# Edge tiles of two phases of a transformer kernel placed in the block loop between them

**Profile.** How to read it: one execution, slowest core, us unless ns; L and a number is a source line. 1 busy time by engine, 2 the same in 40 slices (tenths; PEclk the granted TensorE clock), 3 DMA queues, 4 the chain that set the end, 5 groups by cost and what they waited for, 6 DMA issues and landing times.

```text
span 5948.6 us, 146596 instructions
## 1 busy us (share of the span) xinstructions
PE 5705.0 (96%) x58112; PEld 2673.0 (45%) x58112; DVE 4144.9 (70%) x10780; ACT 3456.8 (58%) x6980; POOL 914.9 (15%) x1873
## 2 busy tenths in 40 slices
PE   8999999999999999996999999999999999999985
PEld 3444444444444444432444444444444444444432
DVE  6878787887888878884666666666666666666633
ACT  4666766676766667663455555555555555555532
POOL 2222222222222222220000000000000000000000
PEclk9999999999999999998999999999999999999987
DMA  3323333333333333322000000000000000000004
GB/s 71 55 51 69 57 66 54 63 56 59 63 52 70 53 66 56 60 50 68 11 8 15 11 11 15 8 15 11 15 29 8 15 11 11 15 8 15 11 29 148
DMA packets 137129, 232.17 MB, mean 39 GB/s; under 512 B 40476, under 2 KB 40604, under 8 KB 135680
## 3 DMA queue, kind: packets, MB, share of 16 engines
q1 hardware_dynamic: 136448, 222.83, 18.1%
HBM read 53.86 MB, written 33.55 MB: 15 GB/s over the span
## 4 chain that ended last, share of the span: by engine, by line
PE 82%; ACT 6%; issue 6%; DVE 3%; DMA 2%; POOL 1%; SPq 0%; POOLq 0%; ACTq 0%; DVEq 0%
PE ps L548 22%; PE ps L677 13%; PE ps L780 12%; PE ps L919 6%; PE ps L949 5%; PE ps L936 5%; PE ps L846 5%; PE ps L866 4%; PE ps L854 4%; ACT pt L1190 3%; PE ps L886 2%; PE ps L824 1%; PE ps L833 1%; DMA xc<-between_phases 1%; DMA xa<-between_phases 1%
## 5 line engine op out<-in xcount | busy, mean ns | idle before, releaser
L1190 ACT ACTIVATE pt<-ps 128x1024 f32<-128x1024 f32 (+7 forms) x2048 | 1237.5, 653 | 616.8 <-PE ps L548 460.4
L677 PE MATMUL ps<-pt,va 128*32 128x512 f32 (+3 forms) x3072 | 1225.0, 487 | 17.9 <-POOL pt L1968 17.9
L677 PE MATMUL ps<-pt,ones 128*32 128x512 f32 (+3 forms) x6144 | 1234.7, 488 | 0.0
L677 PE MATMUL ps<-pt,vs 128*32 128x512 f32 (+3 forms) x3072 | 1228.3, 488 | 0.0
L1552 DVE CUSTOM_DVE_ANT_0 junk<-ps,causal 128x128 bf16<-128x128 f32 (+3 forms) x2048 | 978.5, 488 | 307.4 <-PE ps L548 291.6
L548 PE MATMUL ps<-kt,qt 96*32 96x512 bf16 (+3 forms) x12288 | 1016.2, 329 | 35.3 <-DVE mc L1552 16.1
L548 PE MATMUL ps<-qt,kt 98*32 98x512 bf16 (+3 forms) x12288 | 834.9, 328 | 22.1 <-ACT pt L1190 21.2
L1556 DVE TENSOR_REDUCE mc<-ps 128x1 f32<-128x512 f32 x1024 | 706.7, 690 | 156.4 <-PE ps L548 125.9
L780 PE MATMUL ps<-wqkv,xs 128*128 128x512 f32 x1536 | 786.1, 621 | 13.8 <-DMA wqkv<-in_wqkv 13.8
L1968 POOL TENSOR_SCALAR_AFFINE_SELECT pt<-pt 128x256 f32<-128x256 f32 x1024 | 459.6, 449 | 1945.0 <-ACT pt L1190 1943.5
L1315 ACT ACTIVATE sm<-sm,mxw 128x256 f32<-128x256 f32 (+1 forms) x1024 | 495.5, 485 | 336.6 <-DVE mxw L1735 336.2
(11 more groups left out here) (147 smaller groups left out, 8543.1 us busy)
## 6 DMA issues: line engine op xcount, KB each, us to landing
qt<-part SPq DMA_DIRECT2D x768, 64.0 KB, 2.4
kt<-part SPq DMA_DIRECT2D x768, 64.0 KB, 2.5
ya<-wy SPq DMA_DIRECT2D x128, 128.0 KB, 2.3
yb<-wy SPq DMA_DIRECT2D x128, 128.0 KB, 2.3
xs<-between_phases SPq DMA_DIRECT2D x32, 512.0 KB, 3.8
between_phases<-xo SPq DMA_DIRECT2D x32, 512.0 KB, 2.8
xt<-in_x SPq DMA_DIRECT2D x16, 512.0 KB, 6.2
between_phases<-z SPq DMA_DIRECT2D x16, 512.0 KB, 2.8
```

Source lines behind the costliest of these rows:

```text
L677: mmi = pe.matmul(ps[32 * q:32 * q + 32, 4 + half, lo - half * 512:hi - half * 512], w, probs(kb)[:, i, lo - first(kb):hi - first(kb)], st ...
L1190: act.activation(probs(kb)[:, i, kb * P - first(kb):1024 - first(kb)], ps[:, 2 * i:2 * i + 2, :].rearrange("p a q -> p (a q)")[:, kb * P:1 ...
```

**Starting point.**

| what | before |
|---|---|
| median of 3 runs | 5952.23 us (5951.93 to 5953.47) |
| profiled execution | 5950.61 us, its span 5948.6 us |
| TensorE busy | 5705.0 us, 96% |
| VectorE busy | 4144.9 us, 70% |
| ScalarE busy | 3456.8 us, 58% |
| GpSimd busy | 914.9 us, 15% |
| DMA moved in the span | 232.17 MB |
| 1024 elements on VectorE (add, subtract, multiply) | 1.22 us |
| Square of 1024, Ln of 512, Exp of 512 on ScalarE | 1.04, 0.69, 0.63 us |
| sum of 2 x 512 on GpSimd | 1.27 us |

**Computes.**

```
x = layernorm(x + differential_attention(x))      # 16 heads, causal, two softmaxes a head
y = x
for l in range(2):                                # two layers
    y = y + local_attention(shift(y)) @ wo        # 8 heads, windows of 128 tokens
    y = y + gated_mlp(layernorm(shift(y)))        # 682 hidden
out = layernorm(x + y)
```

**Patch.** The second phase's first loads are issued three heads before the end of the first phase, into buffers laid over operands that are no longer read; the window masks are made during the last head but one. The last sequence's output projection, residual sum, mean, variance and normalisation (`tail_out`, `tail_mean`, `tail_variance` and the functions with `_z`) run in the slots of the second phase's first four windows. The third pass is taken out: in the second layer the result of a half stays on the chip, the first phase's tile is loaded into `xf`, and sum, mean, variance and normalisation of a half are done beside the next half, its two mean matmuls in PSUM bank 6. The last but one and the last half are done in the tail. The two channels' tiles are summed on GpSimd before each mean matmul, so that a mean takes one matmul where the third pass took two.

```diff
+            def load_second_phase():
+
+                for u in range(UNROLL):
+                    sp.wait_ge(op_ready[u], sent(12 * ALL // UNROLL))
+                for half in range(2):
+                    sp.wait_ge(stored[half], sent(1))
+                load(0, 0)
+                fill(wqkv[0], "wqkv", 0, wq_ready[0])
+                sp.dma_start(scl[:], d["scl"]).then_inc(tab_ready, 16)
+                sp.dma_start(tabs[1][:], d["tabc"]).then_inc(tab_ready, 16)
+                load(0, 1)
 
...
+                if g == ALL - 3:
+                    load_second_phase()
...
+            def load_first(m):
+
+                n = m - FIRST
+                b, half = divmod(n, 2)
+                if n:
+                    sp.wait_ge(storedf, sent(n))
+                sp.dma_start(xf[:, :, :],
+                             d["sx"][b, :, :, half * 512:half * 512 + 512].rearrange("c p t -> p c t")).then_inc(xf_ready, 16)
+
+            def store_last(m):
+                n = m - FIRST
+                b, half = divmod(n, 2)
+                sp.wait_ge(last_done, done(n + 1))
+                sp.dma_start(d["out"][b, :, :, half * 512:half * 512 + 512].rearrange("c p t -> p c t"),
+                             xf[:, :, :]).then_inc(storedf, 16)
+
+            def hand_over(m):
+
+                if m < FIRST:
+                    store(m)
+                    return
+                if m > FIRST:
+                    store_last(m - 1)
+                load_first(m)
 
             def store(m):
...
+            def tail_out(n, f):
+                b, oc, half = nb - 1, n % 2, n // 2
+                if f == 0 and n == 1:
+                    pe.wait_ge(vt_done, done(1))
+                if f == 0 and n == 2:
+                    pe.wait_ge(lv_done, done(b * 2 + 1))
+                if f == 0 and n == 3:
+                    pe.wait_ge(vt_done, done(2))
+                pe.wait_ge(yn_done, done(b * 4 + f + 1))
+                mmi = pe.matmul(ps[:, TAIL_BANK[n], :], wc[:, f, oc * P:(oc + 1) * P],
+                                ya[:, f, half * 512:half * 512 + 512], start=f == 0, stop=f == 3)
+                if f == 3:
+                    mmi.then_inc(out_full, 1)
+
+            def tail_mean(half, c):
+                if c == 0:
+                    pe.wait_ge(z_done, done((nb - 1) * 4 + 2 * half + 2))
+                mmi = pe.matmul(ps[:, TAIL_MEAN[half], :], mean_w[:], z[:, c, half * 512:half * 512 + 512],
+                                start=c == 0, stop=c == 1)
+                if c == 1:
+                    mmi.then_inc(mean_full, 1)
+
+            def tail_variance(half, c):
+                if c == 0:
+                    pe.wait_ge(sq_done, done((nb - 1) * 2 + half + 1))
+                mmi = pe.matmul(ps[:, TAIL_VAR[half], :], mean_w[:], rest[:, c, :], start=c == 0, stop=c == 1)
+                if c == 1:
+                    mmi.then_inc(var_full, 1)
 
             def project(W, n, bank, kc):
...
@@ values(W, kc)
                     pe.wait_ge(vt_done, done(W))
+                    if W == 0:
+                        pe.wait_ge(max_free, done(SLOTS_ALL))
+                    if W == 1:
+                        pe.wait_ge(cen_done, done((nb - 1) * 2 + 1))
+                    if W == 2:
+                        pe.wait_ge(cen_done, done((nb - 1) * 2 + 2))
+                    if W == 3:
+                        pe.wait_ge(lv_done, done((nb - 1) * 2 + 2))
...
@@ weigh(W, hp), hp == 0
+                    n_last = half_of(W) - 1 - FIRST
+                    if n_last >= 0 and W % 4 == 1:
+                        pe.wait_ge(lc_done, done(n_last + 1))
+                    if n_last >= 0 and W % 4 == 2:
+                        pe.wait_ge(ll_done, done(n_last + 1))
...
+            def final_mean(m, W):
+                n = m - FIRST
+                if n < 0:
+                    return
+                pe.wait_ge(xfc_sum, done(n + 1))
+                pe.wait_ge(o_read, done(W))
+                pe.matmul(ps[:, 6, :], mean_w[:], bothf[:, 0, :], start=True, stop=True).then_inc(lm_full, 1)
+
+            def final_variance(m, W):
+                n = m - FIRST
+                if n < 0:
+                    return
+                pe.wait_ge(lqc_sum, done(n + 1))
+                pe.wait_ge(o_read, done(W))
+                pe.wait_ge(lc_done, done(n + 1))
+                pe.matmul(ps[:, 6, :], mean_w[:], bothf[:, 1, :], start=True, stop=True).then_inc(lvar_full, 1)
+
             def gate(m, j, beside, kcs=(0, 1)):
...
@@ gate(m, j, ...), m < 0
+                    for kc in kcs:
+                        if j < 4:
+                            tail_out(2 + j // 2, j % 2 * 2 + kc)
+                        if j == 4:
+                            tail_mean(1, kc)
...
@@ attend(W), W % 4 == 1
                     transpose_p(W, 1)
+                    final_mean(m - 1, W)
                     scores(W, 3)
...
@@ attend(W), W % 4 == 2
                     values(W, 1)
+                    final_variance(m - 1, W)
                     scores(W, 2)
...
@@ tail
+            final_mean(m - 1, LAST)
             mean(m)
+            final_variance(m - 1, LAST)
             variance(m)
...
+            final_mean(m, LAST)
+            final_variance(m, LAST)
...
+            def final_squares(m):
+                n = m - FIRST
+                if n < 0:
+                    return
+                act.wait_ge(lc_done, done(n + 1))
+                act.wait_ge(lqc_sum, done(n))
+                act.activation(sqx[:, :, :], xf[:, :, :], ACT.Square).then_inc(lq_done, 1)
+
+            def final_inverse(m):
+                n = m - FIRST
+                if n < 0:
+                    return
+                act.wait_ge(lvar_full, done(n + 1))
+                act.wait_ge(last_done, done(n))
+                act.activation(rlx[:, :], ps[:, 6, :], ACT.Ln, bias=eps_c[:, 0:1]).then_inc(ll_done, 1)
+                act.wait_ge(ll_done, done(n + 1))
+                act.activation(rlx[:, :], rlx[:, :], ACT.Exp, scale=-0.5).then_inc(lr_done, 1)
 
...
@@ VectorE, after its loop over the heads
-            normalise(ALL - 1)
-            J = nb * 4 - 1
-            sum_group(J)
-            for half in range(2):
-                half_statistics(J, half)
-            statistics(J)
-            over_time(J)
-            for n in range(4):
-                add_x(nb - 1, n, n)
-            for half in range(2):
-                centre(nb - 1, half, 4 + half)
-            for half in range(2):
-                divide(nb - 1, half)
-            dve.wait_ge(k2_ready, done(4))
+            dve.wait_ge(k2_ready, done(3))
             dve.wait_ge(tab_ready, sent(2))
...
+            normalise_head(ALL - 1)
             dve.wait_ge(tab_done, done(LAYERS))
...
+            def final_add(m):
+                n = m - FIRST
+                if n < 0:
+                    return
+                dve.wait_ge(xo_done, done(2 * m + 2))
+                dve.wait_ge(xf_ready, sent(n + 1))
+                dve.tensor_tensor(xf[:, :, :], xo[:, :, :], xf[:, :, :], ALU.add).then_inc(xf_sum, 1)
+
+            def final_centre(m):
+                n = m - FIRST
+                if n < 0:
+                    return
+                dve.wait_ge(lm_full, done(n + 1))
+                dve.tensor_tensor(xf[:, :, :], xf[:, :, :], ps[:, 6, :].unsqueeze(1).broadcast_to([P, 2, 512]),
+                                  ALU.subtract).then_inc(lc_done, 1)
+
+            def final_normalise(m):
+                n = m - FIRST
+                if n < 0:
+                    return
+                dve.wait_ge(lr_done, done(n + 1))
+                dve.tensor_tensor(xf[:, :, :], xf[:, :, :], rlx[:, :].unsqueeze(1).broadcast_to([P, 2, 512]),
+                                  ALU.mult).then_inc(last_done, 1)
...
+            J = nb * 4 - 1
             norms(0)
             rotate_own(0)
             rotate_other(0)
+            sum_group(J)
+            for half in range(2):
+                half_statistics(J, half)
+            statistics(J)
             combine(0)
+            over_time(J)
             for W in range(LAST):
...
+            final_add(m - 1)
             residual(m, 0)
             residual(m, 1)
+            final_centre(m - 1)
             centre(m)
+            final_normalise(m - 1)
             divide(m)
             for j in range(HB):
                 gated(m, j)
...
-            four(0, 0, True)
-            with dve.Fori(1, nb // 2) as q:
-                four(dve.snap(q * 4), q, False)
-            centre_unit(nb * 2 - 1, 3)
-            divide_unit(nb * 2 - 2, 2)
-            divide_unit(nb * 2 - 1, 3)
+            final_add(m)
+            final_centre(m)
+            final_normalise(m)
...
+            def final_channels(m):
+                n = m - FIRST
+                if n < 0:
+                    return
+                pool.wait_ge(xf_sum, done(n + 1))
+                pool.wait_ge(lm_full, done(n))
```

(181 more changed lines are left out.)

129 lines of the change are left out of this document (65 added, 64 removed).

**After the run.** The edit saved 2.6% of the run time.

The changed kernel takes 5797.78 us (median of 4 runs, 5795.40 to 5801.55) against 5952.53 us before (here the median of 4 runs): a ratio of 0.9741 (95% interval 0.9725 to 0.9756). The profiled execution took 5798.98 us, its span 5797.2 us, 151.4 us less than that of before.

What follows compares the result with a forecast made beforehand. TensorE was taken as the bound between the two edges, 2793 of 2800 us busy, with chains of waits at the edges. From 5952 us, 115 at the end and 32 in the middle came off: 5805 us, range 5785 to 5835.

Steps and rivals of the forecast that it cites:

- the third pass's chain: Behind the last feed-forward output: the 168 us pass over sixteen tiles, paced by load, sum and store, loses 147 us.
- one tile's chain and its store: Behind the last feed-forward output: one tile's chain, from add to store, stays and takes 16 us with hand-overs.
- The price in the second layer: Second layer: fifteen tiles each add 1.7 us of TensorE matmuls (26 us) and 0.4 us of waits (6 us).
- The second to last tile in the tail: Serial tail at the end: finishing the tile before the last one there delays the tail by an estimated 5 us.
- The boundary: Between the phases: projections start at 2703, transposes about 2720.5, 38.5 us earlier; less 6 us, net 32 us.
- The filling of the slots: Second phase's first four blocks: 21 us of moved TensorE matmuls fill empty feed-forward slots, charged at 6 us.
- The way to slower: Second layer: TensorE stands out some 10 us for each of fifteen tiles, 153 us, giving about 5958 us; slower 0.02.

**Why the prediction held, and which of its terms were off.**

The forecast was 5805 us (5785 to 5835), the measured time 5797.8. It said that the last pass costs its whole span because nothing runs beside it, and that its work costs little between the second layer's matmuls; and that at the boundary of the phases the tail's chain and the loads can be hidden.

**Main cause: the third pass's chain is gone.** Behind the last feed-forward output there were 168.2 us, in which TensorE was busy for 89 us at 0.75 of its clock; now there are 16.35 us, one tile's chain and its store (forecast: 16). That the 16 came out is partly luck: its two mean matmuls took 2.07 us each where 0.9 was forecast, with TensorE granted 0.58 of its clock in this stretch, and the hand-overs between engines took 0.5 us in all where 2.3 were allowed. With the third pass alone put back the kernel took 5924.6 us, only 33 us less than before on that chip; so of the 155 us some 122 (154.8 less 33.0, each against the kernel of before on its own chip) come from this half of the change, its price in the second layer already paid (127 if the two times, from different chips, are subtracted). The forecast had the pass paced by load, sum and store. The loads were indeed 82 us of its chain, but taking them out of it did not shorten the pass: with the addition and the multiplication of a tile exchanged on VectorE, its 51 us of waits for loads vanished, waits for TensorE and ScalarE took their place, and the kernel was 8 us slower. No engine was busy for more than 89 of the 168 us, and it is the turn-taking that the change took out.

**The price in the second layer** was forecast as 1.7 us of TensorE and 0.4 us of waits for each of fifteen tiles, 32 us. It was 2.29 us in each of fourteen blocks (a block is four windows, the distance between two feed-forward outputs), 32.0 us; the fifteenth tile falls into the tail, and the forecast had charged it in both places, so that the equal sums are partly luck. TensorE's busy time rose by 1.98 us a block: from the start of a final tile's mean matmul to the next matmul the trace has 0.95 us, and there are two. The rest is a wait of 0.3 us, once a block and absent before, for a gated product of the feed-forward part that VectorE makes a little later. With both mean matmuls of a tile doubled a block grew by another 1.72 us: on an engine that is busy for 95.66 of 95.97 us a matmul costs its own 0.86 us. The Trainium skill, FP8 and Floating Point Precision, TensorE Precision Notes, has true fp32 as four passes through the array; the trace agrees, since 0.86 us for 512 columns are four times 512 cycles at the granted 2.4 GHz.

**The second to last tile in the tail** was the term that was mis-sized most: forecast 5 us, measured 0.6 (from the last but one output to the last 57.58 us, before 56.98). TensorE was busy for 46.9 us of this stretch, before 43.9, so the tile's two matmuls went into time in which it had stood, and the tile's other operations beside them. In the experiments the stretch took from 55.8 us, with this tile in it, to 58.4 us, with its mean matmuls doubled, so that 0.6 us is within what it varies.

**The boundary** was forecast as 38.5 us at the second phase's first transposes less 6 us for the matmuls that fill the empty slots: 32 us. The sum came out at 32.0, but with errors that cancel. The forecast had the second phase's projections start at 2703 us, where it put the end of the last head's matmuls. The head's last matmuls ended at 2705 already before the change, the last head ended 5.6 us later after it, and the projections started at 2710.6; the transposes came 34.8 us earlier. Of the 5.6 us, 1.9 were there before the changed part began, and 3.7 are VectorE's scaling of the rotation tables, now beside GpSimd's masks of the last head. With the scaling left out the last head took 13.14 us, as before (13.13), in place of 16.88. The Trainium skill, SBUF — State Buffer, "SBUF: two separate sides", says that a VectorE instruction with two SBUF inputs and a GpSimd one that reads SBUF exclude each other for a whole instruction; by that rule each mask waits for one multiplication, and the trace agrees (two masks took 4.79 us beside two multiplications of 4.70 us together, and 0.41 us each without them).

The filling of the slots cost 2.8 us in this pair of traces and not 6: from the first transposes to the first feed-forward output the changed kernel took 191.95 us and that of before 189.16, though it had some 21 us more of matmuls to do. But in four executions with these slots filled the stretch took 191.9 to 193.9 us, and with the tail put back ahead of the second phase and the early loads kept, the slots empty again, 187.6 us. So the cost is 3 to 6 us, and the forecast 6 is at its upper end rather than clearly wrong. TensorE had stood idle for parts of this stretch; with the slots filled it was granted 0.93 to 0.95 of its clock in place of 0.88 to 0.89 with empty ones, and its busy time rose by only 10.8 us (14 in the slower two of the four). With the tail put back in that way it took 23.0 us longer from the last head but one to the first feed-forward output than in the changed kernel, of 33.9 us that the change had gained between these two points: two thirds of the boundary's gain are the tail's new place, a third the early loads.

**The way to slower**, TensorE standing out each tile's chain of some 10 us, did not happen: in the second layer TensorE waited for no final tile in any block. A tile's operations are spread over three windows of 23 us, and each matmul comes well behind its input: in one block GpSimd's sums were ready at 4603.6 and 4623.2 us, and their matmuls started at 4615.4 and 4638.6.

The profiled spans differ by 151.4 us, the medians by 154.8: the profiled execution of the kernel of before was 1.9 us under its median, that of the changed kernel 1.2 us over.

**What to carry to other kernels.**

A pass at the end whose engines take turns costs its whole span, and in a loop bound by TensorE the same work costs only its matmuls (here 2.3 us a tile in place of 10); price it by the pace of the matmuls in the trace of before, and look for the waits afterwards. Hide a chain rather than reorder it: an exchange of two instructions may only move the wait to the next link, as it did here for 8 us. When an operation is moved ahead, ask which engine it now runs beside, here VectorE's products of two tiles in memory beside GpSimd's masks.

**What was not expected of the hardware.**

GpSimd's mask of 128x256 took 2.4 us in place of 0.41 while VectorE multiplied two tensors of 128x2048, though the two share no data; TensorE then waited 2.0 us for the mask, and its granted clock was 0.83 from 2700 to 2710 us after that wait, where it had been 1.00 before the change. With the scaling left out the clock was 1.00 in that stretch. The other way round, with some 21 us of matmuls put into idle slots the granted clock rose from 0.89 to 0.95 and TensorE's busy time by 10.8 us, half of that sum (by 14 us, at a clock of 0.93, in two of the four kernels with filled slots); how much of the saving is the clock's was not measured by itself.
